# Input, weights and first norm of a 32x256x128 network in one block, with the input in five pieces

## The diff under test

The entry's blocks become one, `enter`. The input comes in five pieces with a semaphore each (1, 2, 4, 4 and 5 tiles), and the transfers of constants, weights and taps are issued between them. The norm's tiles are unrolled; the addition to X goes from VectorE to GpSimd, over a new pair of buffers `normed`; the logarithm for the first norm is taken ahead of the other. GpSimd zeroes the rows at the start and forms conv_in behind tiles 10 and 11. ScalarE makes A, skip and out_proj behind its last tile, and TensorE the products for out_proj behind its last variance.

```diff
@@ -207,40 +207,165 @@
 DIRS = "fb"
-def mamba_weights(nc, mem):
+X_CHUNKS = ((0, 1), (1, 3), (3, 7), (7, 11), (11, 16))
+def enter(nc, mem, X, U, x_in, loads):
     w = mem.w
     with ExitStack() as ctx:
-        (exp_done, products) = ctx.enter_context(signals(nc, "mw", "exp", "products"))
+        def sb(name, *shape):
+            return ctx.enter_context(nc.sbuf_tensor("enter_" + name, [D, *shape], F32))
+        sq, logv, log1, normed = sb("sq", 2, T), sb("logv", 2, T), sb("log1", 2, T), sb("normed", 2, T)
+        ps_mean = [mem.bank[0], mem.bank[1]]
+        ps_var = [mem.bank[2], mem.bank[3]]
+        rstd1 = [mem.bank[4], mem.bank[5]]
+        rstd = [mem.bank[6], mem.bank[7]]
+        (consts_landed, consts16_landed, mamba_landed, taps_landed, mean_ready, centered, squared, var_ready, logged, rstd1_ready, rstd_ready,
+         normed_ready, added, scaled, shifted, exp_done, products, prepared) = ctx.enter_context(signals(
+             nc, "enter", "consts", "consts16", "mamba", "taps", "mean", "centered", "squared", "var", "logged", "rstd1", "rstd",
+             "normed", "added", "scaled", "shifted", "exp", "products", "prepared"))
+        x_landed = ctx.enter_context(signals(nc, "enter_x", *[str(c) for c in range(len(X_CHUNKS))]))
         block = ctx.enter_context(nc.Block())
-        @block.scalar
-        def _(act):
-            for d, c in enumerate(DIRS):
-                nc.scalar.activation(mem.A[:, d, :], w["A_log_" + c], ACT.Exp).then_inc(exp_done, 1)
-        @block.vector
-        def _(dve):
-            dve.wait_ge(exp_done, 2 + LEAD)
-            nc.vector.tensor_scalar(mem.A[:, :, :], mem.A[:, :, :], -1.0, None, ALU.mult)
-            for d, c in enumerate(DIRS):
-                for h in range(HALVES):
-                    nc.vector.tensor_scalar(mem.skip[:, d, h, :], mem.ident, w["D_" + c][:, h:h + 1], None, ALU.mult)
-            for d, c in enumerate(DIRS):
-                in_xc = w["in_" + c][:, 0:256].unsqueeze(1).to_broadcast([D, 4, 256])
-                nc.vector.tensor_tensor(mem.conv_in[:, d, :, :], w["taps_" + c].rearrange("p (k c) -> p k c", k=4), in_xc, ALU.mult)
-            dve.wait_ge(products, 1 + LEAD)
-            for d in range(2):
-                nc.vector.tensor_copy(mem.out_proj[:, d, :, :], mem.bank[d][:, 0:256].rearrange("p (h o) -> p h o", h=2))
+        gamma, beta = w["gamma_a"], w["beta_a"]
+        def chunk_of(t):
+            return [c for c, (lo, hi) in enumerate(X_CHUNKS) if lo <= t < hi][0]
+        @block.sync
+        def _(sp):
+            def load_x(c):
+                lo, hi = X_CHUNKS[c]
+                sp.dma_start(X[:, lo * T:hi * T], x_in[:, lo * T:hi * T]).then_inc(x_landed[c], 16)
+            sp.dma_start(*loads["consts"]).then_inc(consts_landed, 16)
+            load_x(0)
+            load_x(1)
+            sp.dma_start(*loads["mamba"]).then_inc(mamba_landed, 16)
+            load_x(2)
+            load_x(3)
+            sp.dma_start(*loads["taps"]).then_inc(taps_landed, 16)
+            load_x(4)
+            sp.dma_start(*loads["consts16"]).then_inc(consts16_landed, 16)
+            sp.wait_ge(consts16_landed, 16 + LEAD)
         @block.tensor
         def _(pe):
+            def mean(t):
+                if t in [lo for lo, hi in X_CHUNKS]:
+                    pe.wait_ge(x_landed[chunk_of(t)], 16 + LEAD)
+                pe.wait_ge(centered, t - 1 + LEAD)
+                nc.tensor.matmul(ps_mean[t % 2], mem.avg, X[:, cols(t)], start=True, stop=True).then_inc(mean_ready, 1)
+            def var(t):
+                pe.wait_ge(squared, t + 1 + LEAD)
+                pe.wait_ge(logged, 2 * (t - 1) + LEAD)
+                nc.tensor.matmul(ps_var[t % 2], mem.avg, sq[:, t % 2, :], start=True, stop=True).then_inc(var_ready, 1)
+            pe.wait_ge(consts_landed, 16 + LEAD)
+            mean(0)
+            mean(1)
+            for t in range(NT):
+                if t + 2 < NT:
+                    mean(t + 2)
+                var(t)
+            pe.wait_ge(mamba_landed, 16 + LEAD)
+            pe.wait_ge(centered, NT + LEAD)
             for d, c in enumerate(DIRS):
                 for h in range(HALVES):
                     last = nc.tensor.matmul(mem.bank[d][:, h * 128:(h + 1) * 128], w["out_" + c][:, h * 128:(h + 1) * 128],
                                             w["proj"][:, d * 128:(d + 1) * 128], start=True, stop=True)
             last.then_inc(products, 1)
+        @block.vector
+        def _(dve):
+            def center(t):
+                if t in [lo for lo, hi in X_CHUNKS]:
+                    dve.wait_ge(x_landed[chunk_of(t)], 16 + LEAD)
+                dve.wait_ge(mean_ready, t + 1 + LEAD)
+                nc.vector.tensor_tensor(U[:, cols(t)], X[:, cols(t)], ps_mean[t % 2], ALU.subtract).then_inc(centered, 1)
+            def norm(t):
+                dve.wait_ge(rstd1_ready, t + 1 + LEAD)
+                dve.wait_ge(added, t - 1 + LEAD)
+                nc.vector.tensor_tensor(normed[:, t % 2, :], U[:, cols(t)], rstd1[t % 2], ALU.mult).then_inc(normed_ready, 1)
+            def scale(t):
+                dve.wait_ge(rstd_ready, t + 1 + LEAD)
+                dve.wait_ge(squared, t + 1 + LEAD)
+                nc.vector.scalar_tensor_tensor(U[:, cols(t)], U[:, cols(t)], gamma, rstd[t % 2], ALU.mult, ALU.mult).then_inc(scaled, 1)
+                dve.wait_ge(scaled, t + 1 + LEAD)
+                nc.vector.tensor_scalar(U[:, cols(t)], U[:, cols(t)], beta, None, ALU.add).then_inc(shifted, 1)
+            center(0)
+            center(1)
+            dve.wait_ge(mamba_landed, 16 + LEAD)
+            for t in range(NT):
+                if t + 2 < NT:
+                    center(t + 2)
+                norm(t)
+                scale(t)
+        @block.gpsimd
+        def _(pool):
+            def square(t):
+                pool.wait_ge(centered, t + 1 + LEAD)
+                pool.sem_inc(PASSED[0], 1)
+                pool.wait_ge(var_ready, t - 1 + LEAD)
+                pool.sem_inc(PASSED[0], 1)
+                nc.gpsimd.tensor_tensor(sq[:, t % 2, :], U[:, cols(t)], U[:, cols(t)], ALU.mult).then_inc(squared, 1)
+            def add(t):
+                pool.wait_ge(normed_ready, t + 1 + LEAD)
+                pool.sem_inc(PASSED[0], 1)
+                nc.gpsimd.tensor_tensor(X[:, cols(t)], X[:, cols(t)], normed[:, t % 2, :], ALU.add).then_inc(added, 1)
+            nc.gpsimd.memset(mem.empty[:, :], 0.0).then_inc(prepared, 1)
+            square(0)
+            for t in range(NT):
+                if t + 1 < NT:
+                    square(t + 1)
+                add(t)
+                if t == 10:
+                    pool.wait_ge(taps_landed, 16 + LEAD)
+                    pool.sem_inc(PASSED[0], 1)
+                    pool.wait_ge(mamba_landed, 16 + LEAD)
+                    pool.sem_inc(PASSED[0], 1)
+                if t in (10, 11):
+                    d, c = t - 10, DIRS[t - 10]
+                    in_xc = w["in_" + c][:, 0:256].unsqueeze(1).to_broadcast([D, 4, 256])
+                    nc.gpsimd.tensor_tensor(mem.conv_in[:, d, :, :], w["taps_" + c].rearrange("p (k c) -> p k c", k=4), in_xc, ALU.mult).then_inc(prepared, 1)
+        @block.scalar
+        def _(act):
+            def rsqrt(t):
+                act.wait_ge(var_ready, t + 1 + LEAD)
+                nc.scalar.activation(log1[:, t % 2, :], ps_var[t % 2], ACT.Ln, bias=mem.eps, scale=1.0).then_inc(logged, 1)
+                nc.scalar.activation(logv[:, t % 2, :], ps_var[t % 2], ACT.Ln, bias=mem.eps2, scale=1.0 + EPS).then_inc(logged, 1)
+                act.wait_ge(logged, 2 * t + 1 + LEAD)
+                act.wait_ge(normed_ready, t - 1 + LEAD)
+                nc.scalar.activation(rstd1[t % 2], log1[:, t % 2, :], ACT.Exp, scale=-0.5).then_inc(rstd1_ready, 1)
+                act.wait_ge(logged, 2 * t + 2 + LEAD)
+                act.wait_ge(scaled, t - 1 + LEAD)
+                nc.scalar.activation(rstd[t % 2], logv[:, t % 2, :], ACT.Exp, scale=-0.5).then_inc(rstd_ready, 1)
+            nc.scalar.preload_act_table_set(LN_AND_EXP)
+            act.wait_ge(consts_landed, 16 + LEAD)
+            for t in range(NT):
+                rsqrt(t)
+            act.wait_ge(mamba_landed, 16 + LEAD)
+            for d, c in enumerate(DIRS):
+                nc.scalar.activation(mem.A[:, d, :], w["A_log_" + c], ACT.Exp).then_inc(exp_done, 1)
+            for d, c in enumerate(DIRS):
+                for h in range(HALVES):
+                    nc.scalar.activation(mem.skip[:, d, h, :], mem.ident, ACT.Identity, scale=w["D_" + c][:, h:h + 1]).then_inc(prepared, 1)
+            act.wait_ge(exp_done, 2 + LEAD)
+            nc.scalar.activation(mem.A[:, :, :], mem.A[:, :, :], ACT.Identity, scale=-1.0).then_inc(prepared, 1)
+            act.wait_ge(products, 1 + LEAD)
+            for d in range(2):
```

(30 more changed lines are left out.)

## The program it belongs to

```python
def _layernorm(x, axis=-1, eps=1e-05):
    m = jnp.mean(x, axis=axis, keepdims=True)
    v = jnp.var(x, axis=axis, keepdims=True)
    return (x - m) / jnp.sqrt(v + eps)
...
x = _layernorm(x, g, b)     # inside the mamba branch, with ln_gamma and ln_beta
xz = x @ in_w.T
...
A = -jnp.exp(A_log)
```

## The kernel as it stood

| | before |
|---|---|
| median of 3 runs | 5706.63 us (5697.85 to 5707.53) |
| the profiled execution's own time | 5695.56 us |
| its span | 5693.6 us |
| DVE, ACT, POOL, PE busy, share of the span | 74%, 54%, 57%, 85% |
| X (4096 KB), issue to landing | 16.5 us |
| mamba weights (1448.5 KB) and taps (1024 KB), issue to landing | 6.1 and 7.5 us |
| the two transfers of constants (142.5 and 256 KB) | 7.1 and 7.4 us |
| moved by DMA in the first 100 us | 7.17 MB |

### One profiled run, no edit

How to read it: one execution, slowest core, us unless ns; L and a number is a source line. 1 busy time by engine, 2 the same in 40 slices (tenths; PEclk the granted TensorE clock), 3 DMA queues, 4 the chain that set the end, 5 groups by cost and what they waited for, 6 DMA issues and landing times. The chain is left out here.

```text
span 5693.6 us, 82351 instructions
## 1 busy us (share of the span) xinstructions
PE 4820.1 (85%) x24074; PEld 2653.9 (47%) x24074; DVE 4222.1 (74%) x6579; ACT 3083.2 (54%) x5281; POOL 3258.8 (57%) x2347
## 2 busy tenths in 40 slices
PE   5898888988888778997878899975997799985996
PEld 1333333333333343444434555543886355543885
DVE  5999999999999386034856788866885566666885
ACT  5666666666666355334545678752331577752331
POOL 3989889898898254213624444436333555646343
PEclk8999999999999999999989999987998899997997
DMA  2233433332222000200001333302564343312665
GB/s 84 90 114 124 133 126 125 130 108 87 86 89 80 7 0 0 90 0 0 0 7 26 98 96 91 90 19 83 187 192 157 83 97 98 97 30 81 190 195 177
DMA packets 209609, 508.04 MB, mean 89 GB/s; under 512 B 32592, under 2 KB 57552, under 8 KB 197840
## 3 DMA queue, kind: packets, MB, share of 16 engines
q1 hardware_dynamic: 190096, 464.92, 26.4%
q0 software_dynamic: 18176, 37.79, 1.8%
q10 hardware_dynamic: 960, 0.79, 0.1%
HBM read 381.73 MB, written 121.63 MB: 88 GB/s over the span
## 5 line engine op out<-in xcount | busy, mean ns | idle before, releaser
L396 POOL TENSOR_TENSOR mamba_bu<-mamba_du,mamba_b_all 128x1024 f32<-128x1024 f32 x512 | 1198.3, 2357 | 180.2 <-PE psum L490 164.5
L667 DVE TENSOR_TENSOR_SCAN mamba_bu<-psum,mamba_bu 128x512 f32<-128x512 f32 x1024 | 1188.8, 1204 | 66.9 <-POOL mamba_bu L396 32.8
L490 PE MATMUL psum<-mamba_bu,consts 128*128 128x512 f32 x2048 | 961.2, 592 | 0.0
L599 ACT ACTIVATE psum<-mamba_delta,A 128x510 f32<-128x510 f32 x1024 | 682.7, 683 | 383.5 <-DVE mamba_bu L667 370.2
L1982 POOL DMA_INDIRECT results<-ffn_moe_y_rows,ffn_moe_row_of x312 | 302.1, 968 | 484.6 <-DVE ffn_moe_y_rows L2139 404.0
L490 PEld LDWEIGHTS psum<-mamba_bu,consts 128*128 128x128 f32 x2048 | 391.4, 191 | 343.6 <-issue 325.4
L2074 ACT ACTIVATE ffn_moe_act<-ffn_moe_act 128x512 f32<-128x512 f32 x344 | 216.8, 630 | 610.3 <-DVE ffn_moe_act L2103 610.3
L673 DVE TENSOR_TENSOR mamba_bu<-mamba_bu,psum 128x1024 f32<-128x1024 f32 x448 | 535.9, 1196 | 2.7 <-PE psum L475 0.5
L2538 POOL TENSOR_TENSOR loc_q_bd<-loc_q_max,weights_l1a 128x512 fp32r<-128x512 f32 x256 | 274.9, 1102 | 356.6 <-DVE loc_q_max L2794 348.7
L2538 POOL TENSOR_TENSOR cau_q_bd<-cau_q_max,weights_l1b 128x512 fp32r<-128x512 f32 x256 | 258.2, 1040 | 237.0 <-DVE cau_q_max L2794 165.1
L2785 DVE TENSOR_REDUCE cau_top<-psum 128x2 f32<-128x512 f32 (+1 forms) x384 | 258.5, 691 | 178.9 <-PE psum L2608 161.9
(11 more groups left out here) (444 smaller groups left out, 11258.9 us busy)
## 6 DMA issues: line engine op xcount, KB each, us to landing
mamba_b_all<-b_rows SPq DMA_DIRECT2D x256, 512.0 KB, 4.4
ffn_moe_w_gu<-gate_up_parts SPq DMA_DIRECT2D x78, 1024.0 KB, 5.2
pairs<-empty_rows SPq DMA_DIRECT2D x16, 2112.0 KB, 9.8
ffn_moe_got<-pairs SPq DMA_DIRECT2D x78, 264.0 KB, 3.0
ffn_moe_w_down<-in_l_moe SPq DMA_DIRECT2D x78, 256.0 KB, 2.7
mamba_c_rows<-b_rows SPq DMA_DIRECT2D x32, 512.0 KB
qk_rows<-loc_qk SPq DMA_DIRECT2D x16, 1024.0 KB, 7.2
ffn_moe_back<-results SPq DMA_DIRECT2D x32, 512.0 KB, 4.7
```

The source lines that it names most:

```text
L396: nc.gpsimd.tensor_tensor(bu[:, J % BU, :, :], du[:, q % 2, :, :], b, ALU.mult).then_inc(bu_ready, 1)
L490: last = nc.tensor.matmul(ysum[:, h, :], mem.ident, bu[:, J % BU, h, :], start=False, stop=(n == NST - 1), skip_group_check=True)
L599: nc.scalar.activation(by_seq(dA[i % DECAYS])[:, :, 1:S], by_seq(delta[:, q % 2, h, :])[:, :, 1:S], ACT.Exp, scale=mem.A[:, q % 2, h * NST ...
L667: nc.vector.tensor_tensor_scan(bu[:, J % BU, h, :], dA[i % DECAYS], bu[:, J % BU, h, :], 0.0, ALU.mult, ALU.add).then_inc(scanned, 1)
```

## Forecast, written ahead of the run

The prediction took the head's wait for full input and prepared weights, then the norm's two-tile loop through GpSimd, as the bound. It summed -15.7 + 1 + 3.5 - 0.5 to about -12 us: 5694 us, range 5684 to 5703.

## Timing with the edit

The kernel needs nearly the same time, 0.15% less.

| | before | after |
|---|---|---|
| median of 20 runs each | 5705.55 us (5693.79 to 5714.68) | 5696.74 us (5685.55 to 5705.1) |
| ratio to before | | 0.9985, 95% interval 0.9978 to 0.9992 |
| profiled execution: time, span | 5695.56, 5693.6 us | 5692.51, 5690.7 us |

The change saves 8.8 us, 0.15%, with an interval of some 4.6 to 12.6 us. The profiled execution of before lies 10 us under the median of its runs and that of after 4 us, so the two spans say little by their difference, and the head of the program is read by itself. Each kernel has one profiled execution.

The account below looks back on a forecast made before the run.

Parts of the forecast that it names:

- The chance it gave most weight: Whole kernel: faster than before by over 0.2%, chance 0.57; within 0.2% had 0.40, slower by over 0.2% 0.03.
- the start: Kernel head: first mean at about 6.8 us instead of 22.50, moving the norm forward by 15.7 us.
- the tiles: Norm: 3.3 us a tile instead of 3.2, so 16 tiles take about 1 us more.
- the two products for conv_in: Norm: two GpSimd products of 2.34 us each fall into its loop; of 4.7 us, 3.5 count.
- The later pieces: Input transfers in the head: pieces after the first come faster than tiles are used; no separate size given.
- The loop over GpSimd: Norm: a loop over two tiles closes through GpSimd, taking 6.55 us for two tiles, 3.3 a tile.
- the lighter VectorE buys nothing: Norm: VectorE loses a 0.69 us operation a tile to GpSimd, yet this gains no time.
- The strongest way to the other side: Norm: GpSimd and VectorE slow each other, 4.4 us a tile, about 5713 us in all; no own chance given.
- The borders: Block borders in the head: fewer barriers give about 0.5 us back.
- ScalarE's preparation hides beside VectorE: Norm's end: ScalarE's preparation, about 2.5 us by estimate, hides beside the last tile's work on VectorE.
- The rest of the program: Everything behind the head, over 5.6 ms: stays as before the change.

## Review

### Why the prediction was right, and where its steps missed

The prediction was 5694 us (5684 to 5703), 12 us less than before; the measured median is 5696.74, 8.8 less (4.6 to 12.6). Range and direction held. The measured base, 5705.55, lay 1.1 us under the 5706.63 that the forecast started from. The chance it gave most weight, over 0.2% faster, did not come: 0.15%. The 12 us stood so near to the 0.2%, 11.4 us, that 0.57 against 0.40 leaned more than a sum of that size carries.

**The main cause.** The norm no longer waits for the whole input, nor for the preparation of the weights in a block ahead of it. The first mean starts at 6.39 instead of 22.50 us. With everything as changed but the input in one transfer behind the weights, it starts at 22.00 and the kernel takes 5715.03 us, 1.0021 of before (1.0012 to 1.003) instead of 0.9985. With the input whole but ahead of the weights it starts at 15.81. So, with the merged block in place, 6.2 of the 16.1 us come with the order of the transfers and 9.4 with the small first piece. The 0.5 that is left is not all that merging the blocks is worth: before, the preparation ended at 20.17 us and the norm's block started behind it, so the pieces needed the merged block to gain more than some 2 us. Pieces in the old blocks were not run.

**The sum fits the head closely, in part by luck.** The forecast was added up to -11.7 us, and mamba's first matmul came 11.8 us earlier. The terms missed by more: the start gave 16.3 us (16.1, and 0.2 between the first mean and VectorE's first product) where 15.7 were forecast, the tiles cost nothing instead of 1, the two products for conv_in 4.3 instead of 3.5, the last tile 0.2 less than before, and the way from the end of VectorE's work to mamba's first matmul took 0.5 more instead of 0.5 less. The misses cancel.

**The start: right.** The first mean was forecast at 6.8 us, 2.8 for the first issue of a transfer and 4 for the landing; the first issue came at 2.87 and the mean at 6.39. The first piece of 256 KB landed 3.0 us after its issue. The Trainium skill, "DMA: Bandwidth & Descriptors", section "Anatomy of one DMA — SWDGE (gpsimd) path", gives about 2.0 us fixed plus the bytes at 436 GB/s, for the path over GpSimd; by that, as an estimate, 256 KB take 2.6 us and the whole input of 4096 KB 11.6. These transfers were issued by SyncE, and took 3.0 and, in the run with the input first, 12.6 us with the constants ahead of them, so they lie 0.4 and 1.0 us above the page's form.

**The later pieces: not all in time.** They were forecast to come faster than tiles are used. TensorE waited 1.7 us, up to 15.13 us, for the piece of tiles 3 to 6. It cost little: the first two tiles took 6.6 us from product to product, the next two 6.3.

**The loop over GpSimd: right in form.** The forecast was 6.55 us for two tiles, the time for one tile's product, its addition to X, the square of the tile after the next, that tile's variance and its activations. Measured were 6.33 (from the product at 25.26 to the one at 31.59), counted from start to start: 0.87 for the product, 1.22 for the addition, 1.28 for the square, 1.17 for the variance and 1.79 for the three activations. GpSimd's two operations were longer than forecast (the addition 1.28 instead of 1.17, the square 1.22 instead of 1.04), the other steps shorter. The forecast named rows for its terms, but 1.2 for the variance and 1.9 for three activations do not follow from their 721 ns a pass and 686 ns an activation; the trace of after bears both out. From first to last product it took 48.83 us before, and 48.79 after with the two products for conv_in moved to VectorE behind the tiles, so the tiles did not get the 1 us longer that was forecast. The step "the lighter VectorE buys nothing" held as well: with the addition back on VectorE, its product in PSUM as before, a tile takes 3.10 us against 3.16. That the unrolled tiles need less than before was not foreseen: before, the steady ones took 3.19 and 3.41 us in turn, the longer step where the loop of pairs goes round. Unrolling was not tried alone.

**What was left out of it.** VectorE's addition of beta went from 0.49 to 1.05 us. The strongest way to the other side had named it (GpSimd and VectorE slow each other) and priced it at 4.4 us a tile. It happened, and cost next to nothing in the steady part: VectorE was idle for only 0.4 of the 6.3 us of two tiles, so it just fitted into the loop over GpSimd. The Trainium skill, "SBUF — State Buffer", section "SBUF: two separate sides", says that VectorE and GpSimd share a port pair as "an exclusive lock, not a bandwidth split", taken by a VectorE operation in a 2-port mode or with two SBUF inputs, the latter only against a GpSimd operation that reads SBUF. The traces agree: the addition of beta takes 0.49 us alone, 1.04 beside a 512-column addition on GpSimd and 1.53 to 1.88 beside a 1024-column product, and it ends 0.3 us behind that product (at 52.40, the product at 52.12); an addition of two SBUF operands takes 1.23 beside a square and 0.69 alone; with one operand in PSUM it takes 0.69 beside the same square. In which mode VectorE ran, no trace shows.

**conv_in on GpSimd: the mis-sized term.** The two products for conv_in were forecast to cost 3.5 us; with them moved to VectorE behind the tiles, the norm from first to last product takes 48.8 us instead of 53.1, so they cost 4.3, nearly all of the 4.5 us that they keep GpSimd busy. In that loop GpSimd also has the addition to X. With that back on VectorE the two tiles beside the products took only 2.4 us more than their 3.10 each, so the other 1.9 us probably come of both standing on GpSimd; that was not tested apart. Moved to VectorE the products take 2.4 us there.

**The borders: the small miss.** "Fewer barriers at the borders give about 0.5 back" did not come true: 5.6 us from the norm's last work to mamba's first matmul before, 5.9 after. That ScalarE's preparation hides beside VectorE held: it ends 0.2 us behind VectorE.

**The rest of the program "is as before": true of the part that was followed here, not in general.** The 11.8 us by which mamba's first matmul is ahead are still 11.9 at an operation 274 us into the mamba stage. But other arrangements of the same head lost up to 7.3 us there: with the addition on VectorE, its product in PSUM, mamba's first matmul was 15.6 us ahead of before, and the same operation only 8.4. In that kernel the granted clock over the first 20 us of the stage is 0.67 (0.84 before and after) and 22 matmuls fit instead of 27. Three kernels at 0.67 and one at 0.75 lost 3.9 to 7.3 us up to that operation, the four at 0.84 at most 1.1. What puts the clock's rise and its next fall early in one and late in another was not settled. The 3 us between 11.8 and the measured 8.8 are within the interval and not explained.

### What to carry to other kernels

Look at what the first operation waits for and when its bytes land: a small first piece with its own signal, ahead of all that is used later, gave most of the earlier start here, and it could do so only since the work that had stood in a block ahead of the norm was moved behind it as well. Before work is moved to an idle engine, close the loop of waits through it: GpSimd had time to spare, and still the moved addition and the moved products lengthened the norm, as they stood one behind the other in a loop of two buffers. Undo a part exactly, down to the memory that an operand lies in; an addition read from SBUF instead of PSUM made two of these runs unfit for their question.

### What was not expected of the hardware

- A VectorE operation of 0.49 us took 1.04 to 1.88 us beside GpSimd's operations on SBUF, and GpSimd's square took 1.22 instead of 1.04. An operand in PSUM kept the addition to X at 0.69 us beside the same square.
- Gains made ahead of a stage may shrink in it: where TensorE's granted clock was 0.67 or 0.75 instead of 0.84 over the first 20 us of the mamba stage, 3.9 to 7.3 us were given back within 280 us.
